# First layer of the cosine attention's small network: one full fp32 product per chunk, or three products of rounded parts

### What is the reference?

```python
    DIM, HEADS, DIM_HEAD, MLP = 128, 16, 64, 512
    q = _split_heads(Qn @ wq, B, Nq)
    k = _split_heads(Kn @ wk, B, Nk)
    v = _split_heads(Vn @ wv, B, Nk)
    qn, kn = _l2norm(q), _l2norm(k)
    attn = jnp.einsum('bhqd,bhkd->bhqk', qn, kn)
    out = jnp.einsum('bhqk,bhkd->bhqd', attn, v)
    x = Q + out @ wo + bo
    xn = _layernorm(x, ln2_g, ln2_b)
    h = jax.nn.gelu(xn @ w1 + b1, approximate=False)   # xn @ w1: the product that changes
    return x + h @ w2 + b2
```

### What does the change do?

The 128x512 fp32 product of each chunk is replaced by three fp32r products that accumulate in the same bank: high weights with high input, high with low, low with high. The weights' two parts are made once by DVE at the start of the stage. The input's high part is a second ACT copy out of bank 7 with a rounded destination; its low part is a DVE subtraction, called in step 1 behind `values`. PE's first chunk waits for all three. The two counters of `xT2s` for the weights stand ahead of the three for each group.

```diff
-    ROUNDED = 4 * TILE + 2 * 4096
+    ROUNDED = 4 * TILE + 2 * 4096 + 1232
...
+        f.w1_h, f.w1_l = k.cut_rounded(f.mc, P), k.cut_rounded(f.mc, P)
+        f.xT2_h, f.xT2_l = k.cut_rounded(TILE), k.cut_rounded(TILE)
...
                 if c == 0:
-                    pe.wait_ge(s["xT2s"], N + 1)
+                    pe.wait_ge(s["xT2s"], 2 + 3 * (N + 1))
                 else:
                     pe.wait_ge(s["hs"], N * f.mc + c)
-                pe.matmul(misc, f.w1[:, c, :], f.xT2, start=True, stop=True).then_inc(s["h"], 1)
+                pe.matmul(misc, f.w1_h[:, c, :], f.xT2_h, start=True, stop=False)
+                pe.matmul(misc, f.w1_h[:, c, :], f.xT2_l, start=False, stop=False)
+                pe.matmul(misc, f.w1_l[:, c, :], f.xT2_h, start=False, stop=True).then_inc(s["h"], 1)
...
                 act.wait_ge(s["xT2"], N + 1)
+                wait(act, s["h"], N * f.mc)
                 act.activation(f.xT2, misc, ACT.Identity, bias=f.bias2[:], scale=f.gain2[:]).then_inc(s["xT2s"], 1)
+                act.activation(f.xT2_h, misc, ACT.Identity, bias=f.bias2[:], scale=f.gain2[:]).then_inc(s["xT2s"], 1)
...
+        def small_part(g):
+            dve.wait_ge(s["xT2s"], 2 + 3 * g.n + 2)
+            dve.tensor_tensor(f.xT2_l, f.xT2, f.xT2_h, ALU.subtract).then_inc(s["xT2s"], 1)
...
                 if b == 0 and has_prev:
                     sums(g.prev())
+                if b == 1 and has_prev:
+                    small_part(g.prev())
                 if b == 1 and has_next:
                     inputs(g.next())
...
+        dve.tensor_copy(f.w1_h, f.w1[:]).then_inc(s["xT2s"], 1)
+        dve.wait_ge(s["xT2s"], 1)
+        dve.tensor_tensor(f.w1_l, f.w1[:], f.w1_h, ALU.subtract).then_inc(s["xT2s"], 1)
         dve.wait_ge(s["parts"], 1)
...
         norm_sums(k.last(f.stage))
+        small_part(k.last(f.stage))
```

### What does the profiler show before the change?

The page is one execution under the profiler, slowest core; times in us unless marked ns, Lnnn a source line. Parts: engine busy times, 40 slices in busy tenths (PEclk is TensorE's granted clock), DMA queues, the critical chain, the costliest instruction groups (busy, mean ns, idle before and its releaser), DMA issues.

```text
span 2090.1 us, 48042 instructions; the slowest of 8 cores (2067.6 to 2090.1 us)
## 1 busy us (share of the span) xinstructions
PE 1890.7 (90%) x19508; PEld 1457.1 (70%) x19508; DVE 1341.2 (64%) x3605; ACT 1111.9 (53%) x1659; POOL 637.3 (30%) x650
## 2 busy tenths in 40 slices
PE   6999999969999997999999999999995959569599
PEld 3666666658888885777777777777772346456498
DVE  3777777556666655766777777667753868548444
ACT  2555555523444433777777777777762814224221
POOL 3111221025555454223333433333320036243100
PEclk9999999979999998999999999999996955575599
DMA  7000000044543540000000000000001000200100
GB/s 200 12 9 9 9 9 9 3 98 92 115 90 85 115 87 9 5 7 5 5 4 5 4 5 5 8 4 2 2 1 41 0 19 1 101 13 1 41 1 11
DMA packets 33026, 64.86 MB, mean 31 GB/s; under 512 B 5465, under 2 KB 11464, under 8 KB 32040
## 3 DMA queue, kind: packets, MB, share of 16 engines
q1 hardware_dynamic: 31712, 61.43, 11.8%
q10 hardware_dynamic: 1096, 0.37, 0.1%
HBM read 60.70 MB, written 1.08 MB: 30 GB/s over the span
## 4 chain that ended last, share of the span: by engine, by line
PE 66%; DVE 6%; issue 3%; ACT 2%; POOL 2%; DMA 1%; SPq 0%; DVEq 0%; POOLq 0%; ACTq 0%
PE psum L1247 7%; PE psum L1653 5%; PE psum L1605 4%; PE psum L1607 4%; PE psum L1606 4%; PE psum L1225 3%; PE psum L1227 3%; PE psum L1226 3%; PE psum L1679 3%; PE psum L1619 3%; PE psum L1634 3%; PE psum L2212 3%; PE psum L2458 3%; PE psum L1686 3%; PE psum L1643 3%
## 5 line engine op out<-in xcount | busy, mean ns | idle before, releaser
L1896 POOL TENSOR_TENSOR sb_arena<-sb_arena 128x1024 f32<-128x1024 f32 x64 | 122.0, 1907 | 441.7 <-DVE sb_arena L1980 441.7
L1326 POOL TENSOR_TENSOR sb_arena<-sb_arena 128x512 f32<-128x512 f32 x144 | 185.8, 1299 | 214.0 <-DVE sb_arena L1438 134.1
L1438 DVE TENSOR_TENSOR sb_arena<-sb_arena,psum 128x512 f32<-128x512 f32 x160 | 108.6, 686 | 165.7 <-PE psum L1227 115.4
L1968 DVE TENSOR_REDUCE sb_arena<-sb_arena 77x16 f32<-77x1024 f32 (+1 forms) x128 | 154.3, 1205 | 71.1 <-ACT sb_arena L1759 50.2
L1301 ACT ACTIVATE sb_arena<-psum 128x512 f32<-128x512 f32 x160 | 95.7, 598 | 191.7 <-PE psum L1227 188.6
L1605 PE MATMUL psum<-sb_rounded 128*77 128x512 f32 (+1 forms) x384 | 182.3, 475 | 3.9 <-DVE sb_rounded L1961 3.9
L541 ACT ACTIVATE sb_arena<-psum 77x1024 f32<-77x1024 f32 x128 | 130.9, 1024 | 94.2 <-PE psum L428 94.2
L1247 PEld LDWEIGHTS psum<-sb_f_down,sb_arena 128*128 128x128 f32 x1280 | 166.5, 192 | 18.3 <-POOL sb_arena L1326 6.4
L1247 PE MATMUL psum<-sb_f_down,sb_arena 128*128 128x128 f32 x1280 | 169.7, 276 | 2.8 <-POOL sb_arena L1326 2.7
L1606 PE MATMUL psum<-sb_rounded 128*77 128x512 f32 (+1 forms) x384 | 151.9, 396 | 0.0
L1607 PE MATMUL psum<-sb_rounded 128*77 128x512 f32 (+1 forms) x384 | 151.9, 396 | 0.0
(11 more groups left out here) (294 smaller groups left out, 4478.6 us busy)
## 6 DMA issues: line engine op xcount, KB each, us to landing
sb_arena<-f_spread SPq DMA_DIRECT2D x32, 1024.0 KB
sb_arena<-f_spread SPq DMA_DIRECT2D x2, 2048.0 KB
sb_arena<-in_ctx_T_dram SPq DMA_DIRECT2D x20, 154.0 KB, 2.2
sb_arena<-in_ctx_tok_dram SPq DMA_DIRECT2D x16, 154.0 KB
sb_x<-in_x_dram SPq DMA_DIRECT2D x2, 1216.0 KB, 14.8
sb_x_wide<-in_f_w_dram SPq DMA_DIRECT2D x1, 2048.0 KB, 9.1
sb_arena<-in_f_w_dram SPq DMA_DIRECT2D x4, 512.0 KB, 7.6
sb_x<-in_x_dram SPq DMA_DIRECT2D x1, 1152.0 KB, 9.2
```

What stands on the lines that cost most here:

```text
L1326: pool.tensor_tensor(f.h[c % f.ring], f.prod[c % 2], f.spread[g.u][:, c, :], ALU.mult).then_inc(s["h"], 1)
L1896: pool.tensor_tensor(q, q, f.inv[1].unsqueeze(2).broadcast_to([P, HEADS, f.hd]), ALU.mult).then_inc(s["qn"], 1)
L1968: dve.tensor_reduce(f.ss[j][0:n], f.sq[j][0:n].rearrange("p (h d) -> p h d", h=HEADS), AX, ALU.add).then_inc(s["ss" + e], 1)
```

### What were the times without the change?

| engine | busy us | share of the span | instructions |
|---|---|---|---|
| PE | 1890.7 | 90% | 19508 |
| PEld | 1457.1 | 70% | 19508 |
| DVE | 1341.2 | 64% | 3605 |
| ACT | 1111.9 | 53% | 1659 |
| POOL | 637.3 | 30% | 650 |

### Did it help?

Slower: a run takes 0.74% more time than it did.

The changed kernel takes 2104.78 us in the median against 2089.04 us; the ratio is 1.0074 with a 95% interval of 1.0052 to 1.0096. That is 15.5 us (10.9 to 20.1 us) slower. The profiled execution's slowest core took 2102.9 us; before it was 2090.1 us. Some executions run slower, with a lower granted clock on one die or both (here one of five, at 2306.55 us), and the ratios compare fast ones alone.

What follows compares the result with a forecast made beforehand. PE was taken to set the pace: +1.6 - 0.7 = +0.9 us for each of 15 groups, +13.5 us, plus last group and weights' parts, +14 us or so: 2103 us, range 2093 to 2111 us, slower 0.85.

Steps and rivals of the forecast that it cites:

- PE sets the pace, so a delay of PE is lost: In the stage of the change PE reads 9 throughout, DVE and ACT 7; delaying PE loses time, shortening its queue wins it.
- What the products give back: In each group, three rounded products replacing each chunk's full fp32 one gain at best about 0.9 us, 0.7 us in the sum.
- four times 0.15 us: In each chunk, three rounded products need 0.70 us of PE against 0.85 us for the full one, 0.15 us less.
- three times 0.12 us: A rounded product behind the fp32 one starts late; 0.12 us more goes where the neighbour is rounded too.
- 0.15 us for the bank: Part of a group's gain taken as lost again, because a chunk also waits for ACT to empty the single bank.
- What the wait costs: Ahead of the first chunk, second ACT copy (0.78 us) and DVE subtraction (0.69 us) hold PE still for almost 1.6 us.
- Start and end of the stage: Weights' parts at the start may add 0.5 us; the last group has +1.5 us for copy and subtraction, about -0.8 us.
- The other way out: Slack at PE's handshakes with ACT and DVE later in the group repays the stall: 2080 us; faster had chance 0.05.

### Why was the prediction right?

**The main cause.** The change was forecast at 2103 us and took 2104.78 us because PE, busy for 99.7% or more of the stage's middle before, now stands still once in each group, ahead of the first of the small network's four products (the chunks), until ACT has made a second, rounded copy of the input and DVE has subtracted it from the full one to get the low part. From ACT's first copy to PE's first product it took 0.93 us before and 2.36 us after, 1.43 us more. With the full fp32 product put back and only the two copies, the subtraction and the wait kept, a group took 1.47 us more than before (47.97 us), and the kernel 1.0100 of the time before. With the rounded products kept and the wait taken away (one copy, no low part), a group took 0.49 us less (46.01 us) and the kernel 0.9961. The sum of the two, 0.98 us, is the 0.99 us that the change costs a group (46.50 to 47.49 us), and 15 groups of it are 14.9 us of the 15.5 us measured. With 1.0 us more at the start of the stage and 0.3 us less at its end the sum is 15.6 us.

**PE sets the pace, so a delay of PE is lost: right.** PE's waits in 600 us of the stage were 0.2 us before and 17.3 us after. With the same work placed so that the projection of the queries lies between the input's transposes and the first chunk, the wait went away from PE and a group took 45.99 us, as short as without copy and subtraction, and the kernel 0.9965 of the time before. So the additional 0.77 us of ACT and 0.68 us of DVE in each group cost nothing by themselves: they stand on engines that are busy 76% and 71% of the time; only their place in the dependence costs.

**What the products give back: mechanism right, size too large.** The forecast was 0.85 us for a full product and 0.70 us for three rounded ones; starts in the changed kernel lie 0.70 us apart (1176.26 to 1176.96). But 0.7 us was forecast for the group, and 0.49 us came. The forecast's own terms give more than it wrote: four times 0.15 us and three times 0.12 us are 0.96 us and not 0.9 us, less 0.15 us for the bank 0.81 us and not 0.7 us. The term that was mis-sized is the late start between the two kinds of product, the three times 0.12 us. It was taken to vanish where the neighbour behind is rounded as well. It did not vanish, it moved: in three of the four chunks the first product now stands behind fp32 work or a wait, and the second follows it after 0.33 or 0.34 us and not 0.23 us (1174.06 to 1174.40, 1178.12 to 1178.45, 1183.25 to 1183.59). That takes back three times 0.1 us, and 0.81 us becomes 0.5 us. Counted to the second rounded product of the projection behind it, the first chunk took 1.20 us before (1163.97 to 1165.17) and 1.04 us after (1174.06 to 1175.10), so 0.16 us were gained and not 0.27 us. The 0.15 us that the single PSUM bank would take back (each chunk waits until ACT has emptied it) did come: from the transposes of the queries to the next chunk were 1.00 us before (1167.19 to 1168.19) and 1.16 us after (1176.96 to 1178.12), since PE only waits longer for ACT's copy. FP8 and Floating Point Precision in the Trainium skill (TensorE Precision Notes) has true FP32 at four passes through the array; the trace agrees roughly, 0.85 us for a full product against 0.23 us for a rounded one of 512 columns, 3.7 times.

**What the wait costs: right, 1.43 us against almost 1.6 us.** The forecast put the second copy's 0.78 us behind the end of the first, and the subtraction behind DVE's scaling of the values (`values`), both in full. In the trace neighbouring instructions of one engine overlap: the second copy began 0.67 us behind the start of the first, the subtraction 0.08 us ahead of the end of `values`. Only the second overlap shortened the wait: the second copy had ended at 1173.14 us, while DVE was in `values` until 1173.41 us, so `values` and the subtraction set the end of it. The forecast had also rounded up by about 0.05 us. ScalarE: Activation LUTs in the Trainium skill (What ACT_TABLE_LOAD costs) states about 93 ns of overlap for ACTIVATEs back to back; the trace agrees with 0.11 us (0.78 less 0.67). VectorE: DVE Perf Modes (The TRN2 errata) in the Trainium skill has 691 ns for an fp32 sum of two tensors of 512 columns; the subtraction took 676 to 693 ns here. The two errors of size, 0.2 us too much gain and 0.15 us too much loss, nearly cancelled: +0.9 us was forecast and +0.99 us measured. That two errors of this size, and the rounding of 0.81 us to 0.7 us, cancel in the group's number is luck.

**Start and end of the stage: wrong in size, and cancelling.** 0.5 us was forecast for making the weights' two parts; DVE does the two steps at 821.16 and 821.58 us directly ahead of the low part of the projections' weights. That begins 1.03 us later for it (822.19), and PE, which waits there for the parts that DVE makes next, stood idle 4.97 us and not 3.91 us. For the last group +0.7 us was forecast, and it became about 0.3 us shorter: from ACT's first copy of the input to the end of the stage 22.1 us before and 21.8 us after. There PE's granted clock reads 0.50 (1.2 GHz), and a chunk took 2.85 us before and 2.42 us after, so four chunks gave back 1.7 us and not 0.8 us, against 1.4 us of wait. The forecast's sum of 13.5, 0.7 and 0.5 us is 14.7 us, which it wrote as 14 us.

**The other way out** was that slack later in the group pays the standstill back, for 2080 us. It doesn't: with the full product put back and the wait kept, PE's first product came 1.46 us later behind the first copy than before (2.39 us against 0.93 us) and the group grew by 1.47 us, so all of the standstill reached its time.

### What carries over to other kernels?

When a product is split into rounded parts, price the making of the parts by what the bottleneck engine does meanwhile, not by the busy time of the engines that make them: here 1.45 us on ACT and DVE cost 1.43 us with a projection of 1.4 us behind the first chunk in PE's queue, and nothing with it ahead. Moving the first chunk back by that independent piece of work, and two of the chunks behind it along with it, turned a loss of 0.74% into a gain of 0.35%. Whether the kernel with the full product would gain by the same move was not run. Where nothing can be moved, run the products that need the late part last; that alone took back 0.44 us in a group here, of a standstill of 1.43 us.

### What did the runs show of the hardware?

- A rounded 128x512 product costs 0.23 us between starts and a full fp32 one 0.85 us, so three rounded ones save only 0.15 us, 18%, at the full clock. At 1.2 GHz, with a copy between the chunks, a chunk was 0.43 us shorter.
- A rounded product behind fp32 work is a little late for its successor: 0.34 us in place of 0.23 us to the second one. The changed kernel shows it where PE has no wait on record (the product ahead of these two is fp32):

```profile
1183.25 0.50 PE L1681 MATMUL psum<-sb_rounded 128*128 128x512 f32 x1
...
1183.59 0.39 PE L1682 MATMUL psum<-sb_rounded 128*128 128x512 f32 x1
```

- The same 0.34 us shows behind a wait with rounded products on both sides: with the product of the low part run last, it started at 1166.98 us behind a rounded one and its wait for the subtraction, and the next at 1167.32 us. So either is enough. The runs don't show whether the two have one cause, and as ends of matmuls are modelled, a short wait can be hidden in the first case.
